# Expert numbers of a mixture-of-experts stage loaded one by one, in an unrolled tile loop on TensorE

### What is the reference?

```python
def reference(x, adj, Wq, Wk, gate_w, gate_b, w1, w2, w3):
    f = layernorm(x)
    att = where(adj > 0, cos_normalize(f @ Wk.T) @ cos_normalize(f @ Wq.T).T, -9e15)
    prop = softmax(att, axis=1) @ f            # rows without a neighbour keep f
    x = x + 0.5 * prop + 0.5 * f
    h = layernorm(x)
    probs = softmax(h @ gate_w + gate_b)
    top_p, top_i = top_k(probs, 2)             # two of 16 experts, renormalised
    for each expert e:
        y[e] = (silu(h @ w1[e]) * (h @ w2[e])) @ w3[e]
    return x + sum over the two experts of top_p * y[top_i]
```

### What does the change do?

The loop over the later tiles is written out on TensorE. The numbers of the first four tiles are loaded within the last chunk of the attention, and each further number by a load of its own, behind the first layer of the preceding tile and ahead of `expert_out`. The matrix work is as before.

```diff
--- before.py
+++ after.py
@@ -68,6 +68,7 @@
     AHEAD, BEHIND = SEGS[1], 3
     BUF = [u % 4 for u in range(G - 1)] + [4]
     LEAD = 3
+    FIRST = 4
     assert G % 4 == 1 and REGION % BLOCK == 0 and SLOTS <= P and BLOCK == 16
 
     with ExitStack() as ctx:
@@ -704,6 +705,13 @@
                                                x_rows[:, k8, k * D // 2:(k + 1) * D // 2].bitcast(F16), id16[:, :])
                 last.then_inc(xt_ps, 1)
 
+            def load_experts(first, count):
+
+
+                return load_values(mybir.EngineType.PE, 1, first, count, E - 1)
+
+            early = []
+
             def chunk(c, last=False):
                 for u in range(G):
                     if u + LEAD < G - (1 if last else 0):
@@ -723,6 +731,7 @@
                     if last and u == G - 3:
                         pe.wait_ge(sched_done, 1)
                         scores(c, G - 1)
+                        early.extend(load_experts(0, FIRST))
 
             chunk(0)
             chunk(1)
@@ -773,17 +782,16 @@
                         last = nc.tensor.matmul(y_bank[b4], hh, wl, start=False, stop=(k == 1))
                     last.then_inc(y_ps, 1)
 
-            def load_experts(first, count):
-
-
-                return load_values(mybir.EngineType.PE, 1, first, count, E - 1)
-
-            expert_of = dict(enumerate(load_experts(0, 7)))
+            expert_of = dict(enumerate(early))
+
+            def load_expert(t):
+
+                expert_of[t], = load_experts(t, 1)
+
             for i in range(EARLY):
                 expert_in(i, i % 8, expert_of.get(i - 1))
-                if i % 8 == 7:
-                    count = min(8, EARLY - i)
-                    expert_of.update(zip(range(i, i + count), load_experts(i, count)))
+                if FIRST <= i + 1 < EARLY:
+                    load_expert(i + 1)
                 expert_out(i, i % 8, expert_of.get(i - 3))
 
                 if i == 2:
@@ -798,18 +806,12 @@
                     transpose_slots(2)
             expert_in(EARLY, EARLY % 8, expert_of[EARLY - 1])
             pe.wait_ge(sched_done, 2)
-            turns = (SLOTS - EARLY) // 8 - 1
-            with pe.Fori(0, turns) as turn:
-                i = turn * 8 + EARLY
-                expert_of_turn = load_experts(i - 3, 11)
-                for k in range(8):
-                    expert_out(i + k, (EARLY + k) % 8, expert_of_turn[k])
-                    expert_in(i + (k + 1), (EARLY + k + 1) % 8, expert_of_turn[k + 3])
-            first = EARLY + 8 * turns
-            expert_of = dict(zip(range(first - 3, SLOTS), load_experts(first - 3, SLOTS + 3 - first)))
-            for i in range(first, SLOTS + 3):
+            load_expert(EARLY)
+            for i in range(EARLY, SLOTS + 3):
                 expert_out(i, i % 8, expert_of[i - 3])
                 expert_in(i + 1, (i + 1) % 8, expert_of.get(i))
+                if i + 1 < SLOTS:
+                    load_expert(i + 1)
 
 
         @block.scalar
```

### What did one profiled run look like?

How to read it: one execution, slowest core, us unless ns; L and a number is a source line. 1 busy time by engine, 2 the same in 40 slices (tenths; PEclk the granted TensorE clock), 3 DMA queues, 4 the chain that set the end, 5 groups by cost and what they waited for, 6 DMA issues and landing times.

```text
span 471.5 us, 15088 instructions
## 1 busy us (share of the span) xinstructions
PE 409.2 (87%) x4868; PEld 347.9 (74%) x4869; DVE 371.3 (79%) x1112; ACT 316.5 (67%) x792; POOL 273.4 (58%) x350
## 2 busy tenths in 40 slices
PE   1787899999999999999999999996887978889910
PEld 0555798999999999999999999996464545656600
DVE  5899979797979888997979888885677846667615
ACT  1776767687777868686777768683565657777800
POOL 4545824175757475565757474663567777566620
PEclk9999999999999999999999999998799999999965
DMA  8500488646647565647556572201222333222049
GB/s 236 211 0 3 157 274 318 220 146 214 182 174 228 175 207 199 218 155 245 175 181 200 186 215 110 67 14 34 59 76 73 137 110 96 69 74 82 26 119 315
DMA packets 43957, 70.48 MB, mean 149 GB/s; under 512 B 5066, under 2 KB 27229, under 8 KB 43796
## 3 DMA queue, kind: packets, MB, share of 16 engines
q1 hardware_dynamic: 34740, 54.00, 37.3%
q0 software_dynamic: 5776, 14.38, 8.5%
q10 hardware_dynamic: 3408, 1.70, 1.2%
HBM read 60.29 MB, written 10.82 MB: 151 GB/s over the span
## 4 chain that ended last, share of the span: by engine, by line
PE 46%; DVE 21%; issue 15%; DMA 6%; ACT 6%; POOL 3%; DVEq 1%; SPq 1%; POOLq 0%; ACTq 0%
DVE p_lo L1034 4%; PE bank L634 4%; PE bank L629 4%; PE o_ps L663 4%; PE o_ps L664 4%; PE o_ps L665 4%; PE bank L631 4%; PE bank L630 4%; DVE mask L1027 3%; PE bank L747 3%; PE bank L760 3%; PE bank L749 2%; PE bank L748 2%; DMA qk_hi<-expert_rows 2%; ACT bank L876 2%
## 5 line engine op out<-in xcount | busy, mean ns | idle before, releaser
L875 ACT ACTIVATE p_hi<-bank 128x512 f16<-128x512 f32 x169 | 101.1, 598 | 62.7 <-PE bank L634 61.5
L1034 DVE TENSOR_TENSOR p_lo<-bank,p_hi 128x512 f16<-128x512 f32 x169 | 115.8, 686 | 28.8 <-ACT bank L876 27.8
L663 PE MATMUL o_ps<-f_aug,p_hi 128*128 128x129 f16 x676 | 124.3, 219 | 2.8 <-DVE p_lo L1034 2.8
L664 PE MATMUL o_ps<-f_aug,p_hi 128*128 128x128 f16 x676 | 124.3, 221 | 0.0
L665 PE MATMUL o_ps<-f_aug,p_lo 128*128 128x129 f16 x676 | 123.7, 219 | 0.0
L876 ACT ACTIVATE bank<-bank 128x512 f32<-128x512 f32 x169 | 100.9, 597 | 0.0
L629 PE MATMUL bank<-qk_hi 128*128 (+1 forms) x338 | 92.2, 273 | 2.7 <-DVE mask L1027 2.7
L634 PE MATMUL bank<-id,mask 128*128 128x128 f16 x676 | 93.2, 220 | 0.0
L631 PE MATMUL bank<-qk_hi,qk_lo 128*128 (+1 forms) x338 | 92.4, 273 | 0.0
L630 PE MATMUL bank<-qk_lo,qk_hi 128*128 (+1 forms) x338 | 92.3, 273 | 0.0
L540 POOL DMA_INDIRECT expert_rows<-adj_sb,y_idx x67 | 65.4, 976 | 31.9 <-issue 21.4
(11 more groups left out here) (191 smaller groups left out, 890.2 us busy)
## 6 DMA issues: line engine op xcount, KB each, us to landing
adj_sb<-in_adj_dram SPq DMA_DIRECT2D x24, 768.0 KB, 5.1
adj_sb<-in_adj_dram SPq DMA_DIRECT2D x12, 1024.0 KB
adj_sb<-in_adj_dram SPq DMA_DIRECT2D x12, 767.0 KB, 5.5
w_raw<-in_L_ffn_w_dram POOLq DMA_DIRECT2D x12, 512.0 KB, 5.8
adj_sb<-routed_rows SPq DMA_DIRECT2D x67, 65.0 KB, 1.9
out_dram<-x_sb SPq DMA_DIRECT2D x5, 320.0 KB, 5.4
qk_hi<-expert_rows SPq DMA_DIRECT2D x4, 320.0 KB, 8.0
qk_lo<-expert_rows ACTq DMA_DIRECT2D x4, 320.0 KB, 8.6
```

The costliest lines, as they stand in the source:

```text
L663: nc.tensor.matmul(o_ps[:, a, 0:D + 1], p_hi[:, b, at], f[:, 0:D + 1], start=first, stop=False)
L664: nc.tensor.matmul(o_ps[:, a, 0:D], p_hi[:, b, at], f[:, LO:LO + D], start=False, stop=False)
L875: nc.scalar.activation(p_hi[:, b, :], bank[b][:, :], ACT.Exp).then_inc(p_hi_done, 1)
L1034: nc.vector.tensor_tensor(p_lo[:, b, :], bank[b][:, :], p_hi[:, b, :], ALU.subtract).then_inc(p_lo_done, 1)
```

### How long did it take before?

| | |
|---|---|
| median of 3 runs | 475.19 us (473.0 to 475.39) |
| the profiled execution | 473.16 us, its span 471.5 us |
| TensorE (PE) busy | 409.2 us, 87% of the span |
| VectorE busy | 371.3 us, 79% |
| ScalarE busy | 316.5 us, 67% |
| GpSimd busy | 273.4 us, 58% |
| chain that ended last | PE 46%, VectorE 21%, issue 15%, DMA 6%, ScalarE 6% |
| PE busy in 400 to 420 us | 18.75 of 20 us, granted clock 1.00 |

### What was predicted before the run?

TensorE was taken to pace the expert stage; later tiles lose 16.4 us and win 6 (+10), early tiles +3, sum +13, taken as +11 us: 486 us, slower, range 466 to 496 us.

### What happened to the run time?

Faster: a run takes 1.3% less time than it did.

| | before | after |
|---|---|---|
| median | 472.81 us (6 runs) | 466.92 us (466.11 to 468.76, 6 runs) |
| ratio | | 0.9874, 95% interval 0.9833 to 0.9915 |
| profiled execution | 473.16 us, span 471.5 us | 466.51 us, span 464.8 us |

A forecast was written before the change was run, and what follows sets the result against it.

The forecast's parts named there:

- Where the change acts: Expert stage, about 330 to 450 us: TensorE sets pace, tiles every 1.40 us, idle 1.19 us per turn.
- What it removes: Five stops between the batches of the later 40 tiles: at most 5 x 1.2 = 6 us saved.
- What it adds: Single-number loads, one per tile: 0.41 us lost on TensorE for each of 40 later tiles, 16.4 us added.
- the batch of four: Load behind a first layer, 1.26 us; next transpose 0.63 us after the last matmul instead of 0.22: 0.41 us lost.
- The early tiles: 23 loads add 9.4 us, three batch stops save about 3 us; half of the 6 us counted: +3 us.
- The way to the other side: Single-number loads vanish behind queued matmuls, all stops go, near 467.5 us; chance of faster by over 0.5%: 0.37.
- bound of 0.8 us: A single-number load under 0.8 us (by 1.26 less 0.41) would vanish behind the queued matmuls.

### Why was the prediction wrong?

**What happened.** The time went from 472.81 to 466.92 us because TensorE no longer stops at the start of each group of eight later tiles. Each stop in the loop cost 1.6 us (12.79 to 12.84 us for eight tiles of 1.40 us), and in the traces it had two causes of about equal size: the load of eleven numbers (1.3 to 1.4 us, too long to be hidden) and the loop itself. Written out with the batches kept, eight tiles still lost 0.7 us and the kernel took 471.8 us; in the loop with short loads they lost 0.8 us and it took 469.72 us; with both parts of the change they lose nothing. The single loads, the new cost, last 0.30 us each and hide entirely behind the queued matmuls.

**Where the change acts: right.** TensorE's pace of 1.40 us per tile bounds the later stage, and it is the pace after the change too.

**What it removes: right in sum, by two errors that cancel.** Five stops of 1.2 us, at most 6 us in all, were forecast as saved; the later tiles win 6.1 us between the two traces. But a stop cost more than its idle time, about 1.6 us in the loop and 1.3 us at the written-out rest, as the tile behind it is slow too; and only four paid, as the first one, 0.75 us of idle time, lies in the stretch before the loop where nothing was won. The load alone was named as the cause of a stop, too; about half was the loop.

**What it adds: wrong, and this failed the forecast.** The prediction priced a load of one number like the batch of four whose load had taken 1.26 us, at 0.41 us of time lost on TensorE for each of the 40 later tiles, 16.4 us. A load of one number takes 0.30 us and costs 0. That price came from two loads, one of four numbers and one of eleven, of nearly equal length, which was read as a length that hardly depends on the count. The same trace spoke against it: TensorE's two loads of eight numbers took 1.96 and 2.00 us, longer than those of eleven. The length depends on where the load begins: in the written-out kernel four numbers from a multiple of four took 0.33 us and left the time at 466.76 us, four numbers from one place ahead of it took 1.03 us and made it 486.94 us. The batch of four that served as the sample began at number 23, one place ahead of a multiple of four, so it was a dear load for its count. Of its 1.26 us, 1.03 us come back with that start at other places of the program; the other 0.23 us stay open (near the same place a single number took 0.90 us, once in each trace that has single loads).

For a load of that kind the price had the right order, and was even low: with 1.03 us loads each later tile loses 0.50 us, and the kernel is about 20 us slower than with single ones. It was the length put into it that turned the forecast round.

**The early tiles: 3 us forecast, none found.** 3 us were counted as added for the 23 early loads, net of three removed stops. With this half alone the kernel took 473.64 us, a ratio to the kernel before of 1.0004 (0.9981 to 1.0027). TensorE passes some early tiles up to 1.06 us sooner, but then waits for other engines: at tile 11 it is idle for 2.06 us in the changed kernel and 1.41 us before, and the two are level again to 0.2 us.

**The way to the other side** was named and led to the right time: a load of one number vanishes, near 467.5 us. Its bound of 0.8 us was too wide, as only about 0.53 us of the 1.03 us loads was hidden; the 0.30 us lie far below either, so it did no harm. That the measured 466.92 us lies inside the wide range of 466 to 496 us is owed to this way, which got a chance of 0.37, and not to the forecast of a slower kernel. More of the trace spoke for short loads: SyncE's loads from the same table took 0.53 to 0.74 us for eight numbers from a multiple of eight, and 1.67 to 1.83 us for eight numbers from elsewhere, in its loop. The spread for the same count was there to be seen. (The aligned ones stood outside the loop and the others within it, so this alone did not settle the cause.)

### What carries over to other kernels?

A read of a number into a register holds back the engine's queue; it is free as long as it is shorter than the work queued ahead of it (an estimate of 0.5 us here), so many short loads behind matmuls beat one long load at a turn. Four numbers were a short load only from a multiple of four, so look at where a batch begins. Before a cost is scaled from a sample, look at the spread over all samples of the same count, and ask in what they differ. Where a load and a loop's start stand at the same place, one idle time has two causes: take each away alone.

### What did the runs show of the hardware?

- Loads of TensorE from the table in SBUF: one number 0.30 us, four from a multiple of four 0.33 us (0.53 us for the first batch, at the table's start), four from one place ahead 1.03 us, eleven from a multiple of eight 1.31 to 1.43 us, eight from numbers 7 and 15 1.96 and 2.00 us. A load that falls into parts at the boundaries of two, four and eight would give this order (one part; three parts for 23 to 26; three for eleven; four for eight from 7); that it works this way is a reading of the lengths, and no run counted the parts. Seven numbers from the table's start, three parts by this reading, took 1.25 us.
- The Trainium skill ("Runtime: NRT & Kernel Launch", section Instruction fetch mechanics) gives a TENSOR_LOAD about 200 ns for each register, even in bulk; it speaks there of the runtime's loads. The kernel's loads from SBUF do not go by the count: one number took 0.30 us, four 0.33 us, and four from another start 1.03 us.
- The start of a turn of TensorE's loop costs about 0.8 us where the loads are short, of which the idle time shown is only 0.2 us; the rest is that the next tiles run slower (1.71 us instead of 1.40 for the first). What part of it is the branch and what the arithmetic on addresses was not taken apart.
- One single load in the early part took 0.88 to 0.90 us in the changed kernel and in all five of its variants, near 374 to 377 us, while GpSimd issued the stores of the padding rows; all others near it took 0.30 us. The cause was not tried.
- Behind the wait of 3.29 us, TensorE's granted clock in the changed kernel was lower; the time windows of the trace (PE, PEld, DVE, ACT, POOL busy, PEclk, DMA share, GB/s):

```profile
376.00:380.00 4.00, 0.71 (x5) 0.22 (x3) 0.67 (x2) 1.27 (x8) 3.09 (x4) 1.00 0.16 55
380.00:384.50 4.50, 4.50 (x27) 2.66 (x27) 2.16 (x7) 2.48 (x10) 3.28 (x5) 0.62 0.50 135
384.50:389.00 4.50, 4.50 (x46) 3.15 (x45) 3.30 (x10) 3.90 (x16) 3.59 (x4) 1.00 0.34 102
```

The mean of 0.62 holds a stretch at 1.2 GHz, in which the first-layer matmuls stand 0.43 us apart instead of 0.22; the two tiles there took 2.29 and 2.34 us. Before the change, after a wait of 2.30 us, the clock stayed at 1.00 and the same tiles took 1.83 and 2.23 us (with a stop of 0.75 us in the second). So idle time ahead of a busy stretch cost more than its own length here. It is not the change as such that brings the wait: the two kernels with loads of four numbers have the same early part, waited 2.1 us there and kept 1.00.
